# Row maxima of the global attention from the keys' high halves, two 64-row products side by side

**Profile.** The page is one execution under the profiler, slowest core; times in us unless marked ns, Lnnn a source line. Parts: engine busy times, 40 slices in busy tenths (PEclk is TensorE's granted clock), DMA queues, the critical chain, the costliest instruction groups (busy, mean ns, idle before and its releaser), DMA issues.

```text
span 1315.3 us, 24361 instructions
## 1 busy us (share of the span) xinstructions
PE 1125.5 (86%) x9453; PEld 694.7 (53%) x9453; DVE 914.7 (70%) x1888; ACT 703.4 (53%) x1550; POOL 288.2 (22%) x298
## 2 busy tenths in 40 slices
PE   4676676764999999999999999999999999589992
PEld 3555555552355555545555545555545554367772
DVE  5799999997956666666666666666666661325774
ACT  3555546541256665655666555666556566244540
POOL 4655655551000000000000000000000000014664
PEclk9888888886799999999999999999999999769995
DMA  9340000001000000000000000000000000001212
GB/s 137 41 51 1 2 2 2 2 2 26 8 0 1 1 1 1 1 1 1 1 1 1 1 1 1 1 1 1 1 1 1 1 1 1 1 1 29 56 51 65
DMA packets 50539, 16.48 MB, mean 13 GB/s; under 512 B 46008, under 2 KB 50168, under 8 KB 50424
## 3 DMA queue, kind: packets, MB, share of 16 engines
q1 hardware_dynamic: 50280, 14.51, 6.8%
q10 hardware_dynamic: 144, 0.42, 0.1%
HBM read 11.64 MB, written 6.49 MB: 14 GB/s over the span
## 4 chain that ended last, share of the span: by engine, by line
PE 61%; DVE 22%; issue 9%; POOL 5%; ACT 2%; DVEq 0%; POOLq 0%; ACTq 0%
PE bank L841 22%; PE bank L830 19%; PE bank L795 10%; DVE scr L1011 3%; DVE scr L1106 3%; DVE scr L961 2%; PE bank L817 2%; DVE xv L953 2%; PE bank L786 1%; POOL scr L516 1%; DVE ln_q L943 1%; DVE ln_s L945 1%; POOL scr L513 1%; DVE scr L988 1%; PE bank L877 1%
## 5 line engine op out<-in xcount | busy, mean ns | idle before, releaser
L640 ACT ACTIVATE scr<-bank,sc 128x320 f32<-128x320 f32 x1000 | 444.6, 536 | 249.3 <-PE bank L830 248.5
L1106 DVE TENSOR_REDUCE scr<-bank 128x1 f32<-128x448 f32 x700 | 402.0, 619 | 231.1 <-PE bank L795 224.2
L830 PE MATMUL bank<-scr,xt 128*128 128x320 f16 x2000 | 362.0, 302 | 4.2 <-ACT scr L640 4.2
L841 PE MATMUL bank<-scr,xv 128*64 128x320 f32 x2000 | 293.0, 440 | 0.0
L830 PEld LDWEIGHTS bank<-scr,xt 128*128 128x128 f16 x2000 | 179.6, 99 | 163.7 <-issue 49.5
L795 PE MATMUL bank<-xt,scr 128*128 128x448 f16 x700 | 227.8, 366 | 5.0 <-DVE scr L1106 1.1
L463 POOL TENSOR_TENSOR ln_s<-ln_s,nhalf 128x5 f32<-128x5 f32 x50 | 58.9, 1178 | 728.8 <-DVE ln_s L947 693.0
L841 PEld LDWEIGHTS bank<-scr,xv 128*64 128x64 f32 x2000 | 135.5, 137 | 131.7 <-ACT scr L640 24.6
L795 PEld LDWEIGHTS bank<-xt,scr 128*128 128x128 f16 x700 | 68.8, 98 | 62.5 <-DVE scr L1106 31.5
L443 POOL TENSOR_TENSOR scr<-scr,cs 32x768 f32<-32x768 f32 x40 | 75.8, 1896 | 3.1
L693 PE MATMUL bank<-scr 128*32 128x128 f32 x800 | 35.6, 340 | 44.9 <-issue 43.5
(11 more groups left out here) (181 smaller groups left out, 1287.9 us busy)
## 6 DMA issues: line engine op xcount, KB each, us to landing
scr<-in_x SPq DMA_DIRECT2D x6, 756.0 KB, 8.6
tokens<-scr SPq DMA_DIRECT2D x20, 160.0 KB, 2.1
out<-tokens SPq DMA_DIRECT2D x56, 56.0 KB
scr<-in_x SPq DMA_DIRECT2D x2, 476.0 KB, 8.0
scr<-in_W SPq DMA_DIRECT2D x3, 256.0 KB, 4.3
scr<-in_x SPq DMA_DIRECT2D x2, 280.0 KB, 6.5
cs<-in_cst ACTq DMA_DIRECT2D x1, 411.0 KB, 4.5
wt<-in_wts SPq DMA_DIRECT2D x1, 361.0 KB, 4.9
```

Of the source, the lines that this page charges most:

```text
L640: a.activation(p32[g % NP][:, HF * hf:HF * hf + HF], bank[(2 * g + hf) % 4][:, 0:HF], ACT.Exp, scale=sc[:, 1:2]).then_inc(S["exp_ready"], 1)
L830: l = t.matmul(bank[n % 4][:, 0:HF], xt[:, kt * 128:kt * 128 + 128], q[i % 3][:, HF * hf:HF * hf + HF], start=j == 0, stop=j == 1)
L841: l = t.matmul(bank[4][64 * hf:64 * hf + 64, 0:HF], xv[:, kt, :], p32[s % NP][:, HF * hf:HF * hf + HF], start=k == 0, stop=k == TILES - 1)
L1106: v.tensor_reduce(mxk[i % 2][:, n // NKC, n % NKC:n % NKC + 1], job_bank(idx)[:, 0:KC], AX.X, ALU.max).then_inc(S["job_used"], 1)
```

**Old kernel.**

| | before |
|---|---|
| time, median of 2 | 1314.86 us (1314.83 to 1314.88) |
| profiled execution | 1317.13 us, span 1315.3 us |
| TensorE busy | 1125.5 us, 86% of the span |
| VectorE busy | 914.7 us, 70% |
| ScalarE busy | 703.4 us, 53% |
| granted TensorE clock, mean | 0.924 of full speed; 0.99 from 600 to 800 us |
| TensorE busy in 600 to 800 us | 195.36 of 200 us |
| VectorE busy in 600 to 800 us | 132.56 of 200 us |

**Task.**

```python
b, s, d = 4, 3136, 64
def _L0_attn_ref(x, Wq, Wk, Wv):
    q = jnp.einsum('bnd,ed->bne', x, Wq)
    k = jnp.einsum('bnd,ed->bne', x, Wk)
    v = jnp.einsum('bnd,ed->bne', x, Wv)
    energy = jnp.einsum('bqd,bkd->bqk', q, k)
    scaling = jnp.asarray(x.shape[-1] ** (-0.5), x.dtype)
    att = jax.nn.softmax(energy, axis=-1) * scaling
    return jnp.einsum('bqk,bkv->bqv', att, v)
h = _L0_tok_ref(x, ...)
h = h + _L0_attn_ref(_layernorm(h, axis=-1), L0_attn_Wq, L0_attn_Wk, L0_attn_Wv)
h = h + _L0_ffn_ref(_layernorm(h, axis=-1), ...)
```

**Patch.** Tiles 13 to 24 of each image are stored in `xt` with their halves swapped (two transposes in place of one, so the keys' high halves lie in rows 64 to 127). The seven M products of 128 rows and 448 columns per tile of queries become four pairs of 64-row products: one over rows 0 to 63 with 416 columns, one over rows 64 to 127 with 368 columns, in two banks of the ring. Both banks are asked for before the first product of the pair. VectorE reduces the two separately, so each tile of queries has eight reductions in place of seven. The constant column 63 of the tokens is now kept in column 127 too.

```diff
-KC = 448
-NKC = NTOK // KC
+UPRIGHT = 13
+NKC = 4
+KC = (UPRIGHT * 128 // NKC, (NTOK - UPRIGHT * 128) // NKC)
...
-        mxk = [cut(UT * NKC).rearrange("p (t k) -> p t k", k=NKC) for _ in range(2)]
+        mxk = [cut(UT * 2 * NKC).rearrange("p (t k) -> p t k", k=2 * NKC) for _ in range(2)]
...
                     if k == 2 - LEAD + n * TILES // (UT * NKC):
                         jobs[g].append(("M", j, n, njobs))
-                        njobs += 1
+                        njobs += 2
                         maxima_jobs[j] = njobs
...
                     for i in range(UT):
-                        l = t.transpose(bank[2][:, :].bitcast(F16)[:, i * 128:i * 128 + 128], xnu[:, i, :], id16[:, :])
+                        dst = bank[2][:, :].bitcast(F16)[:, i * 128:i * 128 + 128]
+                        if g % UPB * UT + i < UPRIGHT:
+                            l = t.transpose(dst, xnu[:, i, :], id16[:, :])
+                        else:
+                            t.transpose(dst[0:64], xnu[:, i, 64:128], id16[:, :])
+                            l = t.transpose(dst[64:128], xnu[:, i, 0:64], id16[:, :])
...
             def q_max(i, n, idx):
                 tt, kc = n // NKC, n % NKC
-                bk_ = xslot(idx)
-                c0 = i // UPB * TILES * 128 + kc * KC
                 if n == 0:
                     t.wait_ge(S["query_high"], 2 * i + 2)
-                t.matmul(bk_[:, 0:KC], qh[i % 3][:, tt * 128:tt * 128 + 128], xt[:, c0:c0 + KC], start=True, stop=True).then_inc(S["job_computed"], 1)
+                pair = [xslot(idx + side) for side in range(2)]
+                for side in range(2):
+                    r, w = slice(64 * side, 64 * side + 64), KC[side]
+                    c0 = i // UPB * TILES * 128 + side * UPRIGHT * 128 + kc * w
+                    t.matmul(pair[side][:, 0:w], qh[i % 3][r, tt * 128:tt * 128 + 128], xt[r, c0:c0 + w], start=True, stop=True).then_inc(S["job_computed"], 1)
...
                     if d % UPB == UPB - 1:
-                        ch(v.tensor_copy(xnu[:, :, 63:64], valid[:, :].rearrange("p (t o) -> p t o", o=1)))
+                        ch(v.tensor_copy(xnu[:, :, 63:128:64], bc(valid[:, :].rearrange("p (t o) -> p t o", o=1), [128, UT, 2])))
                     elif d % UPB == 0 and d:
-                        ch(v.tensor_copy(xnu[:, :, 63:64], ones[:, 0:UT].rearrange("p (t o) -> p t o", o=1)))
+                        ch(v.tensor_copy(xnu[:, :, 63:128:64], ones[:, 0:2 * UT].rearrange("p (t o) -> p t o", o=2)))
...
             def k_max(i, n, idx):
-                v.wait_ge(S["job_computed"], idx + 1)
                 if n == 0 and i >= 2:
                     v.wait_ge(S["maxima_ready"], i - 1)
-                v.tensor_reduce(mxk[i % 2][:, n // NKC, n % NKC:n % NKC + 1], job_bank(idx)[:, 0:KC], AX.X, ALU.max).then_inc(S["job_used"], 1)
+                for side in range(2):
+                    v.wait_ge(S["job_computed"], idx + side + 1)
+                    k = n % NKC + side * NKC
+                    v.tensor_reduce(mxk[i % 2][:, n // NKC, k:k + 1], job_bank(idx + side)[:, 0:KC[side]], AX.X, ALU.max).then_inc(S["job_used"], 1)
```

**Predicted.** TensorE was taken to bound the global attention; ring waits of 10 to 16 us over 20 units, plus 0 to 3 us for transposes, less 3 us for plain rounds, gave 1324 us, range 1300 to 1345.

**Effect.** The kernel now needs 5.6% more time.

The changed kernel takes 1388.56 us (1384.60 to 1392.52) against 1314.86 us: a ratio of 1.056, interval 1.043 to 1.069. It is slower by 74 us, and outside the predicted range. (The energies, with which the global attention's rounds begin and end, run from 352.0 to 1124.9 us before, and not only to 1080.)

The account below looks back on a forecast made before the run.

Parts of the forecast that it names:

- the 60 us which the fewer columns promise: Global attention: four overlapped pairs in place of seven maxima products take 0.6 us less a round, 60 us over 100 rounds.
- the ring's waits: Rounds with other VectorE work: TensorE waits for banks, adding 0.5 to 0.8 us a unit, 10 to 16 us over 20 units.
- the fourth and last pair: Plain round: it waits for the fifth reduction until about 3.8 us in, against 4.15 before until values start; 0.2 us saved.
- pairs that run one after the other: Global attention: if a pair's halves do not overlap, 0.16 us is added per round, about 1340 us in all.
- the 3 us taken off for the plain rounds: Global attention's plain rounds: 3 us subtracted from the forecast time for what these rounds may gain.
- a pair by its columns: Global attention: an overlapped pair costs 416/448 of a 0.187 us maxima product, 0.17 us, so four pairs 0.7 us.
- The 48 extra transposes: Window phase: the additional transposes add 0 to 3 us.
- The strongest rival: Global attention: pairs overlap, the ring keeps up through most rounds, a third of 60 us kept, 1295 us; faster by over 2%: 0.06.

**Why the prediction was wrong.**

**What it had right.** It said that the 60 us which the fewer columns promise would not arrive, since a pair needs two of three banks and TensorE would wait for a reduction. That is the main cause of the measured outcome: added waits for VectorE. With the reductions cut to 32 columns, so that banks come free at once, the changed kernel took 1310.5 us in place of 1388.6, and a unit of queries 39.07 us in place of 42.08; the same cut in the kernel before was worth only 0.73 us a unit. So 2.28 of the 3.36 us that a unit grew by are added waits. With full 128-row products in the pairs the kernel was just as slow (1388.6 us), and with those products asked for one bank at a time and spread over the steps it took 1338.7 us.

**The term that failed most: the size of the ring's waits.** The prediction put them at 0.5 to 0.8 us a unit; a unit grew by 3.36 us. It had two rounds of five 0.45 us longer, two 0.2 us shorter and one unchanged; all five grew, the round with the closing work by 1.04 us, the one with a query projection by 0.97, the other three by 0.39 to 0.49.

In a plain round, where VectorE does nothing but reduce maxima, it let the fourth and last pair start about 3.8 us in, behind the fifth reduction, and so saved 0.2 us up to the values. Measured, that pair starts 4.36 us in (785.95 less 781.59), and the values 0.47 us later than before. The first reduction starts 1.04 us in, not 0.94. The first four take 2.15 us, not 2.1. VectorE then stands idle for 0.43 us until the third pair is made, where the prediction left about 0.2: the two pairs before had held TensorE longer than their columns, and the second had waited 0.19 us for a bank. The fifth reduction takes 0.59 us, not 0.55. And 0.15 us pass from its end to the next product, which the prediction put at nothing. So a pair that waits for the one before it comes 1.12 us behind it: 0.38 from product to reduction, 0.59 for the reduction, 0.15 back.

For pairs that run one after the other, the prediction added 0.16 us a round, 1340 us. The kernel with 128-row pairs, which is that case, took 1388.6 us and 3.54 us a unit more than the kernel before. A small slip besides: the 3 us taken off for the plain rounds were already in the count of rounds that get shorter.

**A term that was missing: the change of rows.** The prediction priced a pair by its columns, 0.17 us. Between 128-row energies a pair holds TensorE for 0.39 us: its weights are not loaded under the energies before it, and those of the energies after it wait for it. With single 64-row products in the kernel before, the change of rows and back cost 0.21 us. With nothing changed but these 64 rows, that kernel went from 1314.0 to 1389.9 us. The overlap is real: with both products forced onto the same rows, and short reductions, a unit took 42.01 us in place of 39.07. But 2.94 us of overlap stand against 4.02 us for 20 pairs a unit that change rows without overlapping. With short reductions the change still loses 1.08 us a unit, 0.11 us of it in each plain round, where no bank is waited for. The Trainium skill, page "TensorEngine Tiling (Array Packing)", section "Key Properties", says both: different tiles can load weights and multiply in parallel, and changing the tiling mode drains the engine. The runs agree, with 2.94 us a unit gained by the overlap and 0.21 us lost for each change and back.

**The two costs don't add up in the changed kernel.** Where the chain of product, reduction and next pair takes 1.1 us, a pair that holds TensorE for 0.39 or for 0.34 us makes no difference: the unit was 42.08 us with 64-row pairs and 42.26 with 128-row pairs. The cost of changing rows hides under the wait, and the gain of the overlap with it. Either burden alone is enough for the whole loss: with single 64-row products in the kernel before, and so no pairs, a unit took 42.39 us and the kernel 1389.9 us.

**Smaller steps.** The 48 extra transposes cost nothing that shows: the first query projection starts at 323.7 us before and 322.4 after. The prediction had no term for the stretch of maxima ahead of the first energies. It took 34.8 us in place of 26.0 and put the first energies 7.5 us later, since a pair can't start while two of the three banks are unread; VectorE stands 0.24 us in each pair. The granted clock was 0.50 there, against 0.63 before. The strongest rival that was written down was a gain, at 1295 us; a loss of 5% got a chance of 0.13 together with every other loss over 2%.

**What stays open.** The kernel with unpaired 128-row products still took 40.19 us a unit against 38.72. It has eight reductions a tile of queries where the kernel before has seven, and its products stand at other steps; how the 1.47 us divide between the two was not tried. Nor was it tried how much of the 50 us comes from asking for one bank at a time and how much from spreading the products, nor the eight 64-row products unpaired. A 64-row pair with a fourth bank was not tried either, since the other five banks are in use.

**What to carry to other kernels.**

A product split over the array's rows is priced with the products around it: here each excursion from 128-row work to 64-row work and back cost 0.21 us, more than the 0.15 us that the overlap of 416 and 368 columns gave (2.94 us for 20 pairs). Work that asks for two of three buffers at once puts a chain (product, reduction, way back, next product: 1.1 us here) where there was slack, so its round trip is read from the trace piece by piece, with the way back and the time in which the reader stands idle. And when the reader engine is two thirds busy in the mean, the rounds have to be looked at one by one: the closing and the projection round gave 1.04 and 0.97 us, the norm, shift and plain rounds 0.39 to 0.49.

**What the runs showed of the hardware that was not expected.**

A single 64-row product of 448 columns between 128-row products held TensorE for 0.40 us where the 128-row one held it for 0.19, with 0.26 us in which no weight load ran ahead of it. Two 64-row products on different rows of the array overlapped fully: 0.28 us from the start of the pair to the next energies, against 0.44 us with both on the same rows.
